# Last stage of a graph-network kernel: output bias and a quarter of the own scaling on GpSimd, own values added by identity products

**Profile.** How to read it: one execution, slowest core, us unless ns; L and a number is a source line. 1 busy time by engine, 2 the same in 40 slices (tenths; PEclk the granted TensorE clock), 3 DMA queues, 4 the chain that set the end, 5 groups by cost and what they waited for, 6 DMA issues and landing times. The chain is left out here.

```text
span 3643.9 us, 83144 instructions
## 1 busy us (share of the span) xinstructions
PE 3159.9 (87%) x20242; PEld 2502.6 (69%) x20242; DVE 2937.0 (81%) x8550; ACT 2643.4 (73%) x7851; POOL 1949.8 (54%) x1669
## 2 busy tenths in 40 slices
PE   1799998799997399999999999929999999999998
PEld 0355554577775288888888888818778877877787
DVE  8788886688884388888888888838889888888896
ACT  0688887699997367777777777517778877877786
POOL 0344443255553477777777777525455544545452
PEclk6899999899999599999999999959999999999999
DMA  1455554698886488888888888645666666666663
GB/s 33 152 202 202 202 203 175 211 310 305 305 306 242 141 290 303 305 302 301 305 305 302 306 305 307 239 149 198 225 220 228 225 214 223 220 219 221 218 232 107
DMA packets 335702, 861.81 MB, mean 237 GB/s; under 512 B 98483, under 2 KB 152922, under 8 KB 323018
## 3 DMA queue, kind: packets, MB, share of 16 engines
q1 hardware_dynamic: 241082, 678.75, 52.2%
q0 software_dynamic: 66256, 78.94, 7.6%
q10 hardware_dynamic: 28224, 102.77, 6.9%
HBM read 521.95 MB, written 416.52 MB: 258 GB/s over the span
## 5 line engine op out<-in xcount | busy, mean ns | idle before, releaser
L2194 ACT ACTIVATE e_mine<-e_mine,e_attention 128x32 f32<-128x32 f32 x3136 | 684.5, 310 | 43.5 <-DVE e_attention L2329 32.0
L1715 PE MATMUL c_qkv_ps<-w_qkv_hi,c_ht_hi 128*128 128x256 f16 x2352 | 642.0, 273 | 0.0
L1715 PE MATMUL c_qkv_ps<-w_qkv_lo,c_ht_hi 128*128 128x256 f16 x2352 | 641.9, 273 | 0.0
L1715 PE MATMUL c_qkv_ps<-w_qkv_hi,c_ht_lo 128*128 128x256 f16 x2352 | 641.8, 273 | 0.0
L2149 POOL DMA_INDIRECT e_kv<-kv_table,e_near x392 | 397.9, 1015 | 127.8 <-issue 98.6
L1607 POOL DMA_INDIRECT c_got<-y_table,c_near x392 | 396.1, 1011 | 109.8 <-issue 87.7
L2141 POOL TENSOR_TENSOR e_kv<-e_kv,e_part_of 128x1024 f32<-128x1024 f32 x98 | 188.7, 1925 | 497.4 <-DVE e_part_of L2362 497.4
L2209 PE MATMUL e_out_ps<-w_out,e_mean_t 128*128 128x256 f32 x1568 | 396.1, 382 | 0.0
L846 PE MATMUL a_h_ps<-a_ht,w_t 128*128 128x512 f32 x784 | 360.8, 603 | 25.2 <-ACT h L794 21.4
L776 POOL DMA_INDIRECT dst_slots<-dst_word,dst_goal x240 | 237.0, 988 | 267.3 <-ACT a_hn L812 188.6
L1109 PE MATMUL mix_ps<-w_mix,hb 128*128 128x256 f32 x1568 | 358.0, 382 | 21.6 <-ACT hb L1078 17.5
(11 more groups left out here) (426 smaller groups left out, 8016.1 us busy)
## 6 DMA issues: line engine op xcount, KB each, us to landing
kv_table<-c_kv SPq DMA_DIRECT2D x98, 1024.0 KB
h_table<-h ACTq DMA_DIRECT2D x98, 512.0 KB
h<-h_table SPq DMA_DIRECT2D x98, 512.0 KB
y_table<-y_out ACTq DMA_DIRECT2D x98, 512.0 KB
agg_table<-agg_out SPq DMA_DIRECT2D x98, 512.0 KB
c_agg<-agg_table SPq DMA_DIRECT2D x98, 512.0 KB
x_table<-c_x SPq DMA_DIRECT2D x98, 512.0 KB
q_table<-c_q SPq DMA_DIRECT2D x98, 512.0 KB
```

The costliest lines, as they stand in the source:

```text
L1715: last = nc.tensor.matmul(qkv_ps[n][:, j * D:(j + 1) * D], h[u][:, kc, j * P:(j + 1) * P], wt[:, kc, n * D:(n + 1) * D], start=m == 0, sto ...
L2194: last = nc.scalar.activation(of_head, of_head, ACT.Copy, scale=attention[u][:, j, h, 0:1])
```

**Starting point.**

| what | value |
|---|---|
| median of 3 runs | 3646.66 us (3636.78 to 3657.93) |
| the profiled execution | 3645.81 us, span 3643.9 us |
| busy share of the span: TensorE, VectorE, ScalarE, GpSimd | 87%, 81%, 73%, 54% |
| stretch from 2550 to 3550 us (last stage): busy TensorE, VectorE, ScalarE, GpSimd | 923.98, 880.83, 790.11, 497.75 us of 1000 |
| granted TensorE clock in that stretch | 0.99 |

**Task.**

```python
x = x + gcn(relu(layernorm(x)), src, dst)          # x1 in the kernel
h = relu(layernorm(x))
q = (h @ Wq + bq) * scaling ; k = h @ Wk + bk ; v = h @ Wv + bv
s = einsum('edh,edh->eh', q[row], k[col])
e = exp(s - segment_max(s, row)[row])
a = e / segment_sum(e, row)[row]
out = segment_sum(a[:, None, :] * v[col], row)
x = x + out.reshape(n, -1) @ Wo + bo
```

**Change tried.** In the last stage the bias is loaded as it is, spread over all partitions, and GpSimd adds it to x1. GpSimd also scales the last of the four rows of the own values; ScalarE keeps the other three. The own values are no longer transposed into a bank of their own: TensorE multiplies them by the identity and accumulates onto `mean_ps`, which is now one bank per half (`kc`), and ScalarE's copy hands the sum on; `add_own` is gone from VectorE. The matmuls of the bias are gone. In preparation, the splitting of the bias into three bf16 parts is gone. In the third stage VectorE takes the evacuation of the values (`evacuate(..., 2)`) ahead of `add_sums(..., 1)`; it stood behind it, at the head of the next step. The one-hots are built by VectorE a step ahead in both kernels; the diff leaves them as they are.

```diff
@@ preparation
-        b_out = sb("b_out", [P, D], BF16)
-        all_b = sb("all_b", [P, P], BF16)
+        b_out = sb("b_out", [P, D])
...
-                    left = b_out_n[:, :]
-                    for third in range(3):
-                        link(v.tensor_copy(b_thirds[:, third, :], left))
...
@@ third stage, VectorE
                 def step(at):
-                    if at(8) is not None:
-                        evacuate(at(8), 2)
...
                     if at(7) is not None:
                         evacuate(at(7), 1)
+                        evacuate(at(7), 2)
                     if at(3) is not None:
                         add_sums(at(3), 1)
@@ last stage, buffers
-            mean_ps = part.enter_context(nc.psum_tensor("e_mean_ps", [P, TILE], F32))
-            own_ps = part.enter_context(nc.psum_tensor("e_own_ps", [P, TILE], F32))
+            mean_ps = [part.enter_context(nc.psum_tensor(f"e_mean_ps{kc}", [P, TILE], F32)) for kc in range(KC)]
@@ last stage, GpSimd
                     if at(3) is not None:
                         t, (w, n) = ring_tile(at(3)), in_ring(at(3), RING)
                         s = in_ring(at(3), SHORT)[0]
+                        hold(pool, x1_loaded[w], n * 16 + 16)
+                        nc.gpsimd.tensor_tensor(x1[w][:, :, :], x1[w][:, :, :], b_out[:, :].unsqueeze(1).to_broadcast([P, ROWS, D]),
+                                                ALU.add).then_inc(biased, 1)
                         hold(pool, part_ready, t + 1)
                         value = kv[w][:, :, D:2 * D].rearrange("p r (h d) -> p r h d", h=H)
                         nc.gpsimd.tensor_tensor(value, value, part_of[s][:, :, :].unsqueeze(3).to_broadcast([P, ROWS, H, DH]),
                                                 ALU.mult).then_inc(shared, 1)
+                    if at(2) is not None:
+                        t, (w, n), u = ring_tile(at(2)), in_ring(at(2), RING), at(2)[1] % 2
+                        hold(pool, mine_loaded[w], n * 16 + 16)
+                        hold(pool, attention_ready, t + 1)
+                        of_last = mine[w][:, ROWS - 1, :].rearrange("p (h d) -> p h d", h=H)
+                        nc.gpsimd.tensor_tensor(of_last, of_last, attention[u][:, ROWS - 1, :, 0:1].to_broadcast([P, H, DH]),
+                                                ALU.mult).then_inc(own_last, 1)
                     if at(-2) is not None:
...
@@ last stage, ScalarE
-                            nc.scalar.activation(mean_t[u][:, kc, :], mean_ps[:, :], ACT.Copy).then_inc(mean_copied, 1)
+                            nc.scalar.activation(mean_t[u][:, kc, :], mean_ps[kc][:, :], ACT.Copy).then_inc(mean_t_ready, 1)
...
-                            for j in range(kc * 2, kc * 2 + 2):
+                            for j in range(kc * 2, min(kc * 2 + 2, ROWS - 1)):
@@ last stage, TensorE
-                        nc.tensor.matmul(out_ps[:, j, :], all_b[:, :], b_out[:, :], start=True, stop=False)
...
                     pe.wait_ge(shared, t + 1)
                     pe.wait_ge(own_shared, t * 2 + 2)
-                    wait_past(pe, mean_t_ready, t * 2 + kc)
+                    pe.wait_ge(own_last, t + 1)
+                    wait_past(pe, mean_t_ready, t * 2 + (kc - 1))
                     for j in range(ROWS):
-                        nc.tensor.matmul(mean_ps[:, j * P:(j + 1) * P], kv[w][:, j, D + kc * P:D + (kc + 1) * P], hot[w][:, j, :],
-                                         start=True, stop=True)
-                    for j in range(ROWS):
-                        last = nc.tensor.transpose(own_ps[:, j * P:(j + 1) * P], mine[w][:, j, kc * P:(kc + 1) * P], ident[:, :])
+                        nc.tensor.matmul(mean_ps[kc][:, j * P:(j + 1) * P], kv[w][:, j, D + kc * P:D + (kc + 1) * P], hot[w][:, j, :],
+                                         start=True, stop=False)
+                        last = nc.tensor.matmul(mean_ps[kc][:, j * P:(j + 1) * P], mine[w][:, j, kc * P:(kc + 1) * P],
+                                                ident[:, :], start=False, stop=True)
                     last.then_inc(mean_ready, 1)
@@ last stage, VectorE
-                def add_own(at, kc):
-                    t, u = ring_tile(at), at[1] % 2
-                    dve.wait_ge(mean_copied, t * 2 + (kc + 1))
-                    v.tensor_tensor(mean_t[u][:, kc, :], own_ps[:, :], mean_t[u][:, kc, :], ALU.add).then_inc(mean_t_ready, 1)
...
-                    dve.wait_ge(x1_loaded[w], n * 16 + 16)
+                    dve.wait_ge(biased, t + 1)
...
+                        wait_past(dve, own_last, t - 1)
```

More of the change, by code:

```diff
@@ L374, in build @@
             n_loads = 14 + H
-            b_out_n = sb("b_out_n", [P, D], where=part)
-            b_rest = sb("b_rest", [P, 2, D], where=part)
-            b_thirds = sb("b_thirds", [P, 3, D], BF16, where=part)
             with nc.Block() as block:
@@ L389, in _ @@
                     pairs = [(w1_n[:, :, :], halves(w1)), (w2_n[:, :, :], halves(w2)), (wg_n[:, :, :], halves(w_gcn)),
-                             (b_out_n[:, :], bo.partition_broadcast(P))]
+                             (b_out[:, :], bo.partition_broadcast(P))]
                     rows_of_head = wo.rearrange("(d h) n -> h d n", h=H)
@@ L439, in _ @@
                     pool.memset(far_end[:, :], 0.0).then_inc(chain, 1)
-                    pool.memset(all_b[:, :], 1.0).then_inc(const_ready, 1)
                     pool.memset(ones[:, :], 1.0).then_inc(const_ready, 1)
@@ L465, in _ @@
                     pe.wait_ge(loaded, 16 * n_loads)
-                    pe.wait_ge(const_ready, 19)
+                    pe.wait_ge(const_ready, 18)
                     for b, w in enumerate((w1_n, wg_n)):
@@ L512, in _ @@
                     dve.wait_ge(edges_loaded, 16 * plan.edge_loads)
-                    dve.wait_ge(const_ready, 19)
+                    dve.wait_ge(const_ready, 18)
                     link(v.tensor_copy(edges_f[:, :, :], edges[:, :, :]))
@@ L2091, in build @@
             own_shared = sem("e_own_shared")
+            own_last = sem("e_own_last")
             shared = sem("e_shared")
@@ L2094, in build @@
             mean_t_ready = sem("e_mean_t_ready")
-            mean_copied = sem("e_mean_copied")
             product_ready = sem("e_product_ready")
             result_ready = sem("e_result_ready")
+            biased = sem("e_biased")
             def flat(tile):
@@ L2206, in product @@
                         row = half * 2 + j
-                        nc.tensor.matmul(out_ps[:, j, :], all_b[:, :], b_out[:, :], start=True, stop=False)
                         for kc in range(KC):
                             last = nc.tensor.matmul(out_ps[:, j, :], mean_t[u][:, kc, row * P:(row + 1) * P],
-                                                    w_out[:, kc, :], start=False, stop=kc == KC - 1)
+                                                    w_out[:, kc, :], start=kc == 0, stop=kc == KC - 1)
                     last.then_inc(product_ready, 1)
@@ L2338, in step @@
                         last.then_inc(hot_h_ready, 1)
-                    if at(3) is not None:
-                        add_own(at(3), 0)
                     if at(0) is not None:
@@ L2369, in step @@
                                         layer[s][:, :, :].unsqueeze(2).to_broadcast([P, ROWS, H, LAYERS]), ALU.mult).then_inc(layered_ready, 1)
-                    if at(3) is not None:
-                        add_own(at(3), 1)
                     if at(4) is not None:
```

**After the run.** New time over old: 1.0665, so slower.

| what | before | after |
|---|---|---|
| median | 3643.78 us (8 runs, 3634.0 to 3657.93) | 3886.99 us (8 runs, 3881.1 to 3889.59) |
| ratio, 95% interval | | 1.0665 [1.0647, 1.0683] |
| span of the profiled execution | 3643.9 us | 3888.2 us |

The kernel became 6.7% slower, about 243 us. The traces say where. The first of the next two fences has lines from the tile views of the kernel before, the second of the kernel after. Columns: count, shortest/median/longest duration in ns, first to last start in us.

The account below looks back on a forecast made before the run. No engine alone; GpSimd's new wait decides: two steps need 15.5 + 10.2 = 25.7 us, 12.85 each, +0.85 us times 98 tiles, about +83 us. Forecast 3722 us, slightly under the sum for overlapping hand-overs, range 3645 to 3785.

Parts of the forecast that it names:

- a chain of GpSimd's program order: Last stage: GpSimd's quarter, gathers, bias addition and multiplication follow the attention in order, 9.6 us; the next mean product needs them.
- quarter 0.5: GpSimd, last stage: scaling one of four rows of own values after the attention, about 0.5 us, a quarter of 1.92.
- gathers 5.1: GpSimd, last stage: four gathers behind the quarter, 1.015 plus 0.27 us idle each, 5.1 us.
- bias 2.1: GpSimd, last stage: bias addition to x1 behind the gathers, between 1.92 and 2.36 us, say 2.1.
- multiplication 1.92 us: GpSimd, last stage: share multiplication behind the bias addition, 1.92 us, ending 15.2 us after the step began, 15.5 with hand-overs.
- The loop takes two steps: Last stage: 15.5 us to the multiplication's end plus 10.2 us from the mean product, 25.7 us for two steps, 12.85 each.
- Identity products, less the bias products that go: TensorE, last stage: identity products instead of transposes +0.9 us a tile, bias products gone roughly 0.4, net +0.5.
- VectorE gains 1.37 us: VectorE, last stage: two additions of 686 ns go, 1.37 us a tile, room TensorE lets it use only in part.
- The swapped evacuation: Third stage: VectorE's evacuation of the values in its new place was claimed to move little.
- the shorter preparation: Preparation: shortening it was claimed to return a few us.

**Why the prediction was right in direction and wrong in size.**

**The main cause.** GpSimd's addition of the bias, 2.36 us a tile on operands in SBUF, together with the share multiplication right behind it, holds up a VectorE operation that reads both of its operands from SBUF: the subtraction of the softmax peaks took 458 ns before and 2271 ns after. VectorE works in order, so the attention comes later with it, and GpSimd's next operations wait for the attention. Cutting the bias addition to 32 of its 1024 elements a partition brought the kernel from 1.0665 of the time before to 1.0128, with the subtraction back at 458 ns. Leaving GpSimd as it was and giving the subtraction one operand from PSUM brought it to 1.0189. In times that is 3887.0 to 3750.6 us, 136 of the 243 us; the ratio makes it 4.8 of 6.7%, because the kernel before took 1% longer beside that run.

- *The forecast: slower, through a chain of GpSimd's program order from the attention over the quarter, the gathers, the bias and the multiplication to the mean product.* Right. The trace after shows that chain, and TensorE waits for the multiplication 150.1 us in 1000. But the chain comes back to the next attention by another way than the forecast said.
- *Its terms: quarter 0.5, gathers 5.1, bias 2.1, multiplication 1.92 us.* They measured 0.65, 5.4 (with the hand-over), 2.36 and 1.92 us: the first three were slightly low.
- *The loop takes two steps and 25.7 us, 12.85 us a tile, about 3722 us in all (1.021).* This step failed. It took every VectorE operation at its duration before (the attention 5.56 us after a step's first TensorE work), so the multiplication of a tile had no way back into the attention of the next except over TensorE's whole step. With the subtraction held up until the multiplication ends, the loop from the multiplication over subtraction, attention, quarter, gathers and bias to the next multiplication closes in one step of 14.47 us. In that step the attention ended 9.0 us after the first TensorE work. The subtraction's stretch is 2.1 us of the 3.5 us more; the other 1.4 us lie ahead of it, where VectorE's masking of the scores started 1.84 us after that work (3008.76 to 3010.60) and not 0.43 as before (3016.57 to 3017.00), and no run takes them apart. The rest of the sum nearly held: with the subtraction's operand from PSUM a tile took 13.2 us and the kernel 3750.6 us, 1.0189 [1.0145, 1.0233].
- *Identity products, less the bias products that go, cost TensorE about 0.5 us a tile, and VectorE gains 1.37 us.* The products are not the loss: with transposes and VectorE's addition back, the kernel still took 1.0579 of the time before. Part of the difference to 1.0665 may be theirs; but in times it is 3894 against 3887 us, and the kernel before took 3681 and 3644 us beside them, so it isn't settled. VectorE's gain was lost again in the subtraction, which grew by 1.81 us a tile.
- *The swapped evacuation moves little, and the shorter preparation returns a few us.* Not so: the last stage began 10.8 us later. The third stage's product of queries and keys ran from 1279.5 to 2366.3 us before and from 1280.1 to 2377.1 us after, so preparation gave nothing back and the third stage lost about 10 us. VectorE's addition of the sums now stands behind one more evacuation, and TensorE's sum waits for it, in the lines from 1500 to 2200 us, first of the kernel before and then of the kernel after. TensorE's transposes there, in turn, lost nearly all of their wait for VectorE. No run put this swap back alone, so that it cost the 10 us is argued and not shown.

```profile
L1702 PE MATMUL c_sum_ps<-c_got,c_sum_hot 128*128 128x256 f32 x496 | 127.6, 380 | 0.0
...
L1690 PE MATMUL c_turn_ps<-ident,c_hn 128*128 128x128 f32 x493 | 78.4, 281 | 40.3 <-DVE c_ht_lo L1759 40.3
```

```profile
L1688 PE MATMUL c_sum_ps<-c_got,c_sum_hot 128*128 128x256 f32 x488 | 131.7, 392 | 38.9 <-DVE c_agg L1753 20.1 <-issue 18.8
...
L1676 PE MATMUL c_turn_ps<-ident,c_hn 128*128 128x128 f32 x488 | 75.0, 276 | 1.8 <-DVE c_ht_lo L1745 1.4
```

My first repair failed for the same reason as the forecast: it left out which VectorE operation GpSimd would hold up. With the quarter moved behind the gathers, the gathers no longer follow the attention, and the subtraction was back at 458 ns, but the kernel still took 1.0439: the bias addition then ran beside the four one-hots, which went from 277 to 947 ns each. Put behind the one-hots, it held up a 32-element comparison (192 to 1806 ns), and the kernel took 1.0291. So in these two the order moved the hold-up and its price. A place in the step without any hold-up was not found, and what the gathers on the chain cost by themselves stays open: the 1.3% that remain with the short bias addition hold them, the quarter, the identity products and the third stage's 10 us together.

**What to carry to other kernels.**

Idle time on GpSimd is not free time if its operations read SBUF: before work is moved there, list the VectorE operations that will run beside it and ask of each whether it is like those held up here: both operands from SBUF, or, as the one-hots, an f16 comparison of an SBUF operand. The price is set less by that operation's own length than by what GpSimd still has to run, and everything behind it in VectorE's order pays it: an operation of 192 ns lost 1.6 us here, one of 458 ns 1.8 us. In the profile such a wait shows as busy time of the victim, so compare mean durations of unchanged lines between two traces before looking at idle times.

**What the runs showed of the hardware that was not expected.**

Three VectorE operations on SBUF operands were not slowed in proportion by a GpSimd operation on SBUF operands beside them but stopped until it ended: the subtraction ended 0.32 to 0.33 us after the share multiplication in two steps running, a 32-element comparison stretched from 192 to 1806 ns ended 0.05 us after the bias addition, and the one-hots 0.21 us after it. A reduction beside the bias addition (`e_peak`) kept its length, 453 ns before and after, and the subtraction did too once an operand came from PSUM (454 ns). The Trainium skill states this rule in "SBUF — State Buffer", section "Who interferes with whom": a VectorE instruction with two SBUF inputs contends with a GpSimd instruction that reads SBUF, as one in a two-port mode does, and whichever issues first holds the shared ports for its whole length. The runs here agree on who contends, by the 2271 ns against 454 ns of the same shape. Of who came first they show something else where two GpSimd operations followed each other closely: the subtraction's record starts at 3011.55, ahead of the multiplication's at 3011.88, and VectorE still came in only after the multiplication.

TensorE's matmuls got longer in some of the steps where it waited for the multiplication (`e_mean_ps` 282 to 306 ns on average over all steps). The granted clock from 2550 to 3750 us was 0.94 after, a mean between the levels of 2.4 and 1.2 GHz, against 0.99 from 2550 to 3550 us before. Eight output products took 1.99 us at 3001.55, and 3.04 us at 3016.42, in a step in which TensorE had stood idle for 2.88 us; the granted clock was 1.00 (2.4 GHz) from 2999.5 to 3014.0 and 0.61, a mean of both levels, from 3016.0 to 3019.5. The chain ran through GpSimd, and no run separates what this cost.
